# Reordering the end of the set-up stage, and splitting the bias rows as 128 partitions of ten columns

**Profiler page.** The page is one execution under the profiler, slowest core; times in us unless marked ns, Lnnn a source line. Parts: engine busy times, 40 slices in busy tenths (PEclk is TensorE's granted clock), DMA queues, the critical chain, the costliest instruction groups (busy, mean ns, idle before and its releaser), DMA issues.

```text
span 1055.2 us, 19249 instructions
## 1 busy us (share of the span) xinstructions
PE 1002.1 (95%) x6232; PEld 862.8 (82%) x6232; DVE 755.7 (72%) x1721; ACT 544.6 (52%) x1493; POOL 188.1 (18%) x270
## 2 busy tenths in 40 slices
PE   6877999998999899989999998999899999999998
PEld 5655677777999789879999988999688888888887
DVE  6877878896888755478888868888485655655544
ACT  4757655533555565567667744665533334334222
POOL 3332201100110232253111111233240000100000
PEclk9988999999999999999999999999999999999999
DMA  7601010001421000000000003444121222122221
GB/s 242 177 13 44 1 13 1 14 7 35 146 64 57 31 3 2 1 1 2 1 0 0 2 14 108 121 119 120 57 81 41 72 76 62 55 78 61 68 64 30
DMA packets 50531, 54.86 MB, mean 52 GB/s; under 512 B 19427, under 2 KB 37677, under 8 KB 49690
## 3 DMA queue, kind: packets, MB, share of 16 engines
q1 hardware_dynamic: 49950, 53.46, 17.2%
q10 hardware_dynamic: 512, 0.52, 0.2%
HBM read 37.84 MB, written 2.58 MB: 38 GB/s over the span
## 4 chain that ended last, share of the span: by engine, by line
PE 50%; DVE 2%; ACT 2%; DMA 1%; issue 0%; PEldq 0%; SPq 0%; DVEq 0%; PEld 0%; ACTq 0%
PE psum L2331 17%; PE psum L2342 9%; PE psum L1603 5%; PE psum L1579 5%; PE psum L1380 3%; PE psum L403 2%; PE psum L1368 2%; PE psum L1589 2%; PE psum L1308 1%; PE psum L1620 1%; PE psum L1359 1%; ACT work L1676 1%; PE psum L2286 0%; DMA zq<-xT_lo 0%; PE psum L1612 0%
## 5 line engine op out<-in xcount | busy, mean ns | idle before, releaser
L328 POOL TENSOR_TENSOR rstd<-ve,mhalf 128x1 f32<-128x1 f32 x114 | 74.4, 653 | 524.0 <-DVE ve L323 523.9
L414 ACT COPY work<-psum 128x256 f32<-128x256 f32 (+2 forms) x241 | 99.5, 438 | 128.3 <-PE psum L403 126.4
L403 PE MATMUL psum<-ident,work 128*128 128x128 f32 (+2 forms) x596 | 99.1, 280 | 6.7 <-DVE work L1536 3.3
L2413 ACT CAST h_hi<-work 128x512 fp32r<-128x512 f32 x68 | 42.3, 622 | 122.2 <-DVE work L2484 95.5
L2474 DVE TENSOR_TENSOR work<-psum,work 128x512 f32<-128x512 f32 x68 | 46.9, 690 | 74.5 <-ACT work L2405 74.3
L2331 PE MATMUL psum<-x_hi,ew_hi 128*128 128x512 f32 (+1 forms) x272 | 86.8, 400 | 0.2
L403 PEld LDWEIGHTS psum<-ident,work 128*128 128x128 f32 (+2 forms) x596 | 70.1, 147 | 19.7 <-DVE work L1536 4.6
L2331 PE MATMUL psum<-x_lo,ew_hi 128*128 128x512 f32 (+1 forms) x272 | 85.3, 395 | 0.0
L2331 PE MATMUL psum<-x_hi,ew_lo 128*128 128x512 f32 (+1 forms) x272 | 84.8, 393 | 0.0
L1676 ACT ACTIVATE work<-psum,small 128x77 f32<-128x77 f32 x256 | 80.6, 350 | 3.8 <-DVE small L1713 3.3
L1842 PE MATMUL psum<-early,work 128*128 128x352 f32 x256 | 80.4, 468 | 1.4 <-ACT zone L644 0.9
(11 more groups left out here) (292 smaller groups left out, 2603.8 us busy)
## 6 DMA issues: line engine op xcount, KB each, us to landing
work<-expert_shares SPq DMA_DIRECT2D x64, 256.0 KB, 3.1
zq<-qT_hi SPq DMA_DIRECT2D x64, 128.0 KB, 3.2
early<-in_experts_in SPq DMA_DIRECT2D x17, 384.0 KB, 3.4
zq<-xT_lo SPq DMA_DIRECT2D x32, 128.0 KB, 3.0
early<-in_W_in SPq DMA_DIRECT2D x2, 1024.0 KB, 5.4
x<-in_x_in SPq DMA_DIRECT2D x3, 512.0 KB, 6.4
out_x<-x SPq DMA_DIRECT2D x3, 512.0 KB, 4.4
early<-in_Wk SPq DMA_DIRECT2D x1, 1024.0 KB, 5.1
```

The source lines that it names most:

```text
L328: pool.tensor_tensor(rstd[:, slot:slot + 1], ve[:, slot:slot + 1], mhalf[:, 0:1], ALU.pow).then_inc(s["rstd_ready"], 1)
L403: last = pe.transpose(dst[0:rows, at:at + n], src, ident[0:n, 0:n])
L414: act.copy(dst, src).then_inc(s["tr_copied"], 1)
```

**Timings so far.**

| | before |
|---|---|
| median of 3 runs | 1059.67 us (1057.75 to 1059.94) |
| profiled execution: its own time, its span | 1056.96 us, 1055.2 us |
| busy over the span: TensorE, VectorE, ScalarE, GpSimd | 1002.1, 755.7, 544.6, 188.1 us |
| 56 to 88 us of the span (32 us): the same four | 23.43, 21.07, 18.41, 10.14 us |
| 56 to 88 us: mean granted TensorE clock | 0.84 |
| 88 to 227 us (139 us): TensorE busy, granted clock | 133.51 us, 0.99 |

**Reference program.**

```python
# layer 0, attention: rows of layernorm(x) against the centred context
scores = einsum('bqd,bkd->bqk', query, values); out = softmax(scores) @ values
# layer 0, feed-forward: weights rounded to FP4 in blocks of 16
scale = max(|w block|) / 6;  q = GRID[searchsorted(MID, |w / scale|)] * sign * scale
# five bias vectors of 256 are added after later matrix products:
biases = concatenate([L1 be, L1 b2, L2 b_out, L2 bias, L3 bo])   # 1280 values
```

**Patch.** The rounding into three bfloat16 parts was done on 96 or fewer partitions of 1280 columns, on ScalarE (`act.copy`) and VectorE. It is now done on VectorE alone, on 128 partitions of ten columns, and three DMAs write the parts to rows 0, 32 and 64 of `brow`, whose other rows GpSimd sets to zero at the start. The load of the biases shrinks from 96 rows to one. ScalarE's share of the FP4 rounding is issued earlier: at t = 12 after the first folded unit and at t = 15 ahead of the units. GpSimd's zeroing of the wide values' targets moves from behind t = 15 to t = 12. The rest of the diff renumbers semaphore counts.

```diff
--- before.py
+++ after.py
@@ -523,10 +523,11 @@
         centred = wm[0:SK, 0:B * D].rearrange("p (b d) -> p b d", b=B)
         wsc = carve(work, at, (64,))
         winv = carve(work, at, (64,))
-        braw = carve(work, at, (NB * D,), F32, 96)
+        braw = carve(work, at, (NB * D // P,))
+        brest = carve(work, at, (NB * D // P,))
+        bparts = [carve(work, at, (NB * D // P,)).bitcast(BF16)[:, 0:NB * D // P] for _ in range(3)]
         scratch[1]["bv"] = carve(work, at, (D,), F32, SK)
         scratch[2]["diag"] = carve(work, at, (KD * (P + 1),))
-        brest = carve(work, aux, (NB * D,), F32, 64)
         aux = [ZONE13_TEMPS]
         k2 = carve(zone13, aux, (KD, D))
         la = carve(zone13, aux, (D,), F32, 16)
@@ -887,11 +888,19 @@
                               src[q % FR:q % FR + z - a, q // FR, :]).then_inc(done, 16)
 
         def bias_vector(dve):
-            dve.wait_ge(q_s["tables"], 3)
-            dve.wait_ge(set_s["filled"], GATE_UP_UNITS)
-            link(dve, dve.tensor_tensor(brest, braw[0:64], brow[0:64, :], ALU.subtract))
-            link(dve, dve.tensor_copy(brow[0:64, :], brest))
-            dve.tensor_tensor(brow[0:32, :], brest[0:32], brow[0:32, :], ALU.subtract)
+            dve.wait_ge(ld["bias"], 16)
+            link(dve, dve.tensor_copy(bparts[0], braw))
+            link(dve, dve.tensor_tensor(brest, braw, bparts[0], ALU.subtract))
+            link(dve, dve.tensor_copy(bparts[1], brest))
+            dve.tensor_tensor(bparts[2], brest, bparts[1], ALU.subtract).then_inc(q_s["tables"], 1)
+
+        def place_bias(sp):
+
+            sp.wait_ge(q_s["tables"], 3)
+            for n, part in enumerate(bparts):
+                sp.dma_start(brow[32 * n:32 * n + 1, :].rearrange("r (p c) -> r p c", p=P),
+                             part).then_inc(ld["bias"], 16)
+            sp.wait_ge(ld["bias"], 16 * 4)
 
         def misc_first(dve):
             s = q_s
@@ -1126,20 +1135,25 @@
                         unit(take_turned, j)
                 if t == 10:
                     act.wait_ge(ld["rows_out"], 32)
-                for _ in range(FOLDS.get(t, 0)):
+                for i in range(FOLDS.get(t, 0)):
                     unit(take_folded, folds // 8, folds % 8)
                     folds += 1
+                    if t == 12 and i == 0:
+                        quantise_due(t)
                 if t == 14:
-                    act.wait_ge(set_s["vp_zero"], 4)
+                    act.wait_ge(set_s["vp_zero"], 5)
                 for _ in range(VALUES.get(t, 0)):
                     unit(take_wide_values, wide)
                     wide += 1
                 if t in (5, 8, 11):
                     for k in range(KD):
                         unit(take_gate_up, (t - 5) // 3, k)
-                if t == 12:
-                    act.wait_ge(ld["bias"], 16)
-                    act.copy(brow[:], braw).then_inc(q_s["tables"], 1)
+            def quantise_due(t):
+
+                for part in part_steps(t):
+                    if part % 4 == 1:
+                        quantise_scalar(act, part // 4)
+
             act.dma_start(ctx1[:], ctx_r).then_inc(ld["ctx"], 16)
             load_gate_up(act, 0, ld["fp4_gate"], last=ACT_SEGMENTS)
             act.wait_ge(ld["gate"], 16)
@@ -1160,10 +1174,11 @@
                     act.wait_ge(s["s_read"], t + 1)
                     act.activation(pr0[p], bank[p][:, 0:SK], ACT.Exp, bias=small[:, p:p + 1],
                                    scale=rstd[:, slot:slot + 1]).then_inc(s["exp_done"], 1)
+                if t == T - 1:
+                    quantise_due(t)
                 setup_units(t)
-                for part in part_steps(t):
-                    if part % 4 == 1:
-                        quantise_scalar(act, part // 4)
+                if t not in (12, T - 1):
+                    quantise_due(t)
             for kt in range(0, FP // P, 2):
                 unit(take_down, kt)
             end_stage(act, "act")
@@ -1234,13 +1249,13 @@
                     bias_low(pool, 1)
                 if t == 12:
                     pool.wait_ge(ld["masks"], 16 * 5)
+                    pool.wait_ge(set_s["filled"], TURNED_UNITS)
+                    zero_outside(pool, v_even, 1)
+                    for v in v_odd:
+                        zero_outside(pool, v[:, None, :], 0)
                 if t >= 12:
                     for n in range(2):
                         value_blocks(pool, 1, 2 * (t - 12) + n)
-            pool.wait_ge(set_s["filled"], TURNED_UNITS)
-            zero_outside(pool, v_even, 1)
-            for v in v_odd:
-                zero_outside(pool, v[:, None, :], 0)
             lead_pool(pool, f_s[0])
             end_stage(pool, "pool")
 
@@ -2578,21 +2593,22 @@
             load_x(3)
             sp.dma_start(raw_d[:, :, 0:FI], fp4_in[2]).then_inc(ld["fp4_down"], 16)
             sp.dma_start(scratch[2]["Wv"], attn_in[2]["Wv"]).then_inc(ld["wv2"], 16)
-            sp.dma_start(braw, bias_rows).then_inc(ld["bias"], 16)
+            sp.dma_start(braw, bias_rows[0:1, :].rearrange("r (p c) -> (r p) c", p=P)).then_inc(ld["bias"], 16)
             sp.dma_start(b1c[:], ffn1_in[2]).then_inc(ld["wo"], 16)
             for l in (1, 2):
                 sp.dma_start(Wo[l], attn_in[l]["Wo"]).then_inc(ld["wo"], 16)
-            sp.wait_ge(set_s["vp_zero"], 1)
+            sp.wait_ge(set_s["vp_zero"], 2)
             sp.wait_ge(set_s["read"], VALUES1_UNIT)
             store_values(sp, 1)
             load_pairs(sp, 1)
             place_keys(sp, 1)
+            place_bias(sp)
             sp.wait_ge(ld["wo"], 16 * 3)
             end_stage(sp, "sp")
             load_small(sp, 3, ("WqT", "Wk", "Wv", "bv"))
             sp.dma_start(Wo[3], attn_in[3]["Wo"]).then_inc(ld["wo"], 16)
             sp.wait_ge(ld["wo"], 16 * 4)
-            sp.wait_ge(set_s["vp_zero"], 5)
+            sp.wait_ge(set_s["vp_zero"], 6)
             sp.wait_ge(f_s[0]["tr_copied"], FFN0_VALUES)
             store_values(sp, 3)
             load_pairs(sp, 3)
@@ -2668,10 +2684,12 @@
             pool.memset(scratch[1]["vp"][64:128], 0.0).then_inc(set_s["vp_zero"], 1)
             pool.wait_ge(pool_chain, 4)
             pool.wait_ge(set_s["vp_zero"], 1)
+            pool.memset(brow[:], 0.0).then_inc(set_s["vp_zero"], 1)
+            pool.wait_ge(set_s["vp_zero"], 2)
             zero_keys(pool, 1)
             start_pool(pool)
             pool.memset(scratch[3]["vp"][64:128], 0.0).then_inc(set_s["vp_zero"], 1)
-            pool.wait_ge(set_s["vp_zero"], 5)
+            pool.wait_ge(set_s["vp_zero"], 6)
             ffn0_pool(pool)
             zero_pads(pool)
             att1_pool(pool)
```

**Forecast.** No engine was taken as full; VectorE, ScalarE and TensorE wait in turn. Terms of 3.1, 3.4, 2.5 and 1.47 us, 10.5 in all, less 2.5 overlap, gave 1059.7 - 8.0 = 1051.7 us, range 1049.0 to 1055.0.

**Effect.** New time over old: 0.9936, so faster.

| | before | after |
|---|---|---|
| median | 1059.8 us (14 runs) | 1052.89 us (14 runs) |
| ratio to the kernel before, 95% interval | | 0.9936 [0.9921, 0.9952] |
| profiled execution: its own time, its span | 1056.96, 1055.2 us | 1052.79, 1051.0 us |
| end of the set-up stage (first load of the next stage issued) | 87.50 us | 80.56 us |
| from VectorE's maximum over 704 columns at t = 12 to that end | 33.79 us | 26.46 us |

The ratio is of the undisturbed runs alone, without one of the 14 after (1066.7 us) that ran slower at a lower granted clock. It is worth 6.8 us; the stage ended 6.9 us earlier. The last row takes out the start, where the changed execution lay 0.4 us behind at t = 12 (54.10 against 53.71 us): its second tile of `x` landed later, and TensorE began on that tile at 7.97 instead of 7.42 us. By the last row the end of the stage became 7.3 us shorter.

The account below looks back on a forecast made before the run.

Parts of the forecast that it names:

- that ring: Set-up stage, 60 to 85 us: VectorE, ScalarE and TensorE wait in turn, none full, so time taken off should shorten it.
- The stages behind it: After 87.5 us: the later stages do the same work and should only move, starting that much earlier.
- VectorE's first wait: At t = 12: of 3.36 us idle for ScalarE's absolute value, about 3.1 us goes when issued early and without the copy.
- The split: Biases, 66.63 to 70.83 us on VectorE: 4.2 us becomes about 0.8 us on ten columns, so 3.4 us go.
- GpSimd's zeroing: End of set-up: ScalarE's 2.54 us wait for the zeroing goes when the zeroing moves ahead.
- TensorE's wait at the end: At t = 15: VectorE's 5.31 us wait goes, but adds only the 1.47 us TensorE waits for the last rounded piece.
- The overlap of 2.5 us: Set-up stage: about 2.5 us of the 10.5 us of gains overlap, leaving 8 us.
- the two reasons given for the overlap: Part of GpSimd's wait ran beside VectorE's rounding; ScalarE, taking its absolute value first at t = 15, waits for VectorE.
- The way to the other side: Bias rows: 20-byte DMAs landing 10 us after the stage's end would give all back, leaving 1062 us; slower 0.03.
- The memset of the rows: At the start: the memset falls into idle GpSimd time.

**Why the prediction was right in direction and size, and which term was wrong.**

The main cause of the gain: in the last 34 us of the set-up stage VectorE, ScalarE and TensorE waited for one another in turn, and the change took two long items out of that ring, VectorE's wide split of the biases and its wait for ScalarE's late absolute value. The end of the stage is measured here from VectorE's maximum over 704 columns at t = 12 to the first load of the next stage. The new split of the biases alone shortened the stage's end by 3.98 us, ScalarE's earlier absolute values alone by 3.38 us, both together by 6.61 us, and the whole change by 7.33 us (33.79 to 26.46 us). The stages behind it moved by 7.0 to 7.1 us up to 367 us of the span. The median fell from 1059.8 to 1052.89 us, where 1051.7 had been forecast, within 1049.0 to 1055.0.

*VectorE's first wait (about 3.1 of the 3.36 us that it waits for ScalarE's absolute value at t = 12).* Held: the idle time in front of the two rounding operations fell from 3.36 to 0.26 us. The absolute value had stood behind four folded units and the copy, not three, and now stands behind one.

*The split (4.2 us to become 0.8, a gain of 3.4).* The mechanism held, the size was a little off: the four operations on ten columns took 1.11 us. With the wide split put back alone in the changed kernel the stage's end took 2.94 us longer.

*GpSimd's zeroing (2.54 us of ScalarE's wait simply go).* This step failed. The wait went, but the memsets were moved to a place where they cost almost as much: VectorE's scale operation on 44 columns, which took 0.43 us before, stood until the last of the six memsets was over and took 2.02 us. It took 2.02 or 2.03 us in the three kernels with the zeroing at that place and 0.42 or 0.43 us in the five without. With the zeroing put back alone the stage's end was only 0.72 us longer, and with the zeroing one tile later, where VectorE has no such operation, it was 1.58 us shorter than with the change as it was made. So the move was worth 0.72 us where it was put, and was worth 0.72 + 1.58 = 2.3 us one tile on, close to the forecast 2.54. The forecast looked only at who waits for the zeroing, and not at what runs beside it at the new place.

The Trainium skill, SBUF — State Buffer, section "Who interferes with whom", has VectorE and GpSimd share one pair of ports, names `tensor_scalar` among VectorE's operations that can need both pairs, and says "Issue order, not op shape, decides who blocks." By that rule the memset, which began 0.52 us earlier, holds the pair; the trace agrees, with 0.43 us without a memset beside it and 2.02 us behind one. The rule speaks of one whole instruction; in this trace the wait went on to the end of a sixth, and the measurement decides.

*TensorE's wait at the end (1.47 us).* Went, as forecast: the transposes began right behind the last wide values, and with ScalarE's old order put back in the changed kernel TensorE waited 1.49 us for the last rounded piece. At t = 15 ScalarE gave 0.39 us for it by waiting for VectorE.

*The overlap of 2.5 us.* The terms summed to 10.5 us, the forecast took 2.5 us off for overlap, and 7.33 us came, 3.2 less than the terms. About 1.6 us of that is the scale operation's stall; with the zeroing one tile later the end of the stage became 8.91 us shorter, 1.6 us less than the terms. Of the two reasons given for the overlap, ScalarE's wait for VectorE at t = 15 came with 0.39 us, and GpSimd's wait running beside VectorE's rounding can be 0.3 us (2.3 of the 2.60 us that ScalarE waits with the zeroing put back). Split and order together gave 0.75 us less than the sum of each alone. Both take the copy of 1.26 us from in front of the absolute value, which may be why; no run shows it. So the nearness of the forecast 8 us to 7.33 us is in part luck: the allowance covered a stall that the forecast did not have.

*The granted clock, which the forecast did not name.* Over the end of the stage TensorE's mean granted clock was 0.85 before and 1.00 after. Before, it was at the lower level (1.2 GHz) from about 64.5 to 71.3 us (it fell in an idle time of 1.70 us that followed one of 1.21 us) and from about 78.1 to 81.6 us (behind an idle time of 2.57 us). By the timelines this did not make the stage long. In the first stretch TensorE was not what the others waited for last: VectorE had no wait above 0.15 us from 62.19 to 76.12 us, and the zeroing that held ScalarE to 75.77 us followed a GpSimd operation that had waited for VectorE. In the second, the rest of the stage from ScalarE's first emptying of wide values took 11.73 us, and 11.83 us at the upper level throughout, in the changed kernel with ScalarE's old order put back.

*The way to the other side (DMAs of 20 bytes each landing after the stage's end).* Did not come: they landed in 2.2 us each, near 71 us, and the stage ended at 80.56. The memset of the rows took 1.17 us at the start, where GpSimd had time, as forecast. It pushed the next memset 1.2 us on, and a VectorE `tensor_scalar` on 256 columns met that one and took 0.73 instead of 0.35 us; TensorE waited for a load until 7.97 us there, 2.3 us behind the end of that stall, so no cost of it shows.

**What to carry to other kernels.**

Where no engine is full and several wait for one another in turn, an item on any of them can cost most of its length, as VectorE's split did here (3.0 us less of it, and 2.94 us of the stage). So spread it over the partitions (128 of ten columns instead of 64 or 32 of 1280 took 1.1 us instead of 4.1 on VectorE, and the copy of 1.26 us on ScalarE fell away) and issue first what another engine waits for. Before moving GpSimd's work to a free place, read what VectorE does in that place: the move saved a wait of 2.5 us and cost a stall of 1.6 us. Changes of a microsecond in a kernel of this length are read from the length of their stage, since medians of 10 and 14 runs could not tell 1.6 us.

**What the runs showed of the hardware.**

One VectorE operation waited through a whole row of GpSimd memsets, not through one: in the changed kernel the scale operation on 44 columns began at 55.02 us, inside the first of six; five of them ended (at 55.63, 55.74, 56.29, 56.37 and 56.91 us) without letting it through, and it ended at 57.04 us, 0.04 us behind the sixth. At the start a `tensor_scalar` on 256 columns that began while a memset ran (at 4.94, 4.94, 5.08 and 5.16 us in four executions) ended at 5.67 or 5.68 us each time, 0.14 or 0.15 us behind the end of that memset.

Stretches with the same instructions repeat closely while the clock is the same. From the end of the set-up stage to SyncE's next store 52.78 or 52.79 us passed in five of the six kernels that were tried, at a granted clock of 1.00, and 54.49 and 54.46 us in the executions before and after, at 0.97: 1.7 us, as much as the zeroing's move to t = 13.

The rest of the program, from the end of the set-up stage to the last instruction, runs the same instructions in the kernels before and after and in the six that were tried, and took 967.7 us in the profiled execution before, 970.4 after and 978.6 with the old split of the biases put back. TensorE's granted clock differed in such stretches, as in the fourth cross-attention from 640 to 735 us (windows, before and with the split put back):

```profile
640.00:735.00 95.00, 93.61 (x768) 88.06 (x768) 81.66 (x202) 60.40 (x110) 26.26 (x25) 0.99 0.42 121
```

```profile
640.00:735.00 95.00, 94.96 (x728) 89.42 (x728) 75.59 (x183) 55.41 (x102) 23.89 (x22) 0.92 0.37 110
```

The stage's first load of weights was issued at 643.27 and 643.23 us; in the same 95 us fewer matmuls were recorded (728 against 768) though TensorE was no less busy. The two loads behind it followed within 12.10 us before, at a granted clock of 1.00, and within 18.57 us with the split put back, at 0.68; from there to the end of the layer the two kept the same pace. These 6.5 us are the greater part of the 10.9 us by which the rest took longer there (978.6 against 967.7 us), and so the kernel with the split put back had a profiled span of 1061.8 us, longer than before, and a median of 1053.91 us; no single span here ranks the kernels. The spans of before and after differ by 4.2 us instead of 6.9 us, most of it in the same way: from the first of the last four such loads to the store of `expert_shares` 32.33 us passed after the change and 29.79 us before, and in the changed execution TensorE was at the lower level for part of the change to the last stage (granted clock 0.75 from 738 to 751.5 us; 1.00 in the stretch that answers to it before).
